# Attention pipeline one slot deeper, and W2's transforms round four banks, in a fused attention and feed-forward kernel

**Trace summary.** How to read it: one execution, slowest core, us unless ns; L and a number is a source line. 1 busy time by engine, 2 the same in 40 slices (tenths; PEclk the granted TensorE clock), 3 DMA queues, 4 the chain that set the end, 5 groups by cost and what they waited for, 6 DMA issues and landing times.

```text
span 3452.2 us, 38775 instructions; the slowest of 8 cores (3426.5 to 3452.2 us)
## 1 busy us (share of the span) xinstructions
PE 3080.0 (89%) x14560; PEld 1411.7 (41%) x14560; DVE 659.8 (19%) x1283; ACT 474.5 (14%) x954; POOL 170.6 (5%) x281
## 2 busy tenths in 40 slices
PE   5777789988888988888888999999699989899995
PEld 3444433333333433333333444444244434344442
DVE  2455212222222122222222110101000200200202
ACT  1333211111111111111111100000000100100101
POOL 0111100000000000000000000000000000000000
PEclk9978899999999999999999999999899999999998
DMA  7544367676667454555564322222455675864753
GB/s 161 102 111 98 66 138 164 141 158 138 160 148 166 118 165 138 154 149 167 149 165 138 94 63 51 52 60 57 155 172 152 216 245 160 255 213 147 254 154 128
DMA packets 168852, 493.72 MB, mean 143 GB/s; under 512 B 13792, under 2 KB 38624, under 8 KB 157920
## 3 DMA queue, kind: packets, MB, share of 16 engines
q1 hardware_dynamic: 131376, 315.07, 27.4%
q0 software_dynamic: 37296, 176.18, 25.6%
HBM read 482.80 MB, written 125.83 MB: 176 GB/s over the span
## 4 chain that ended last, share of the span: by engine, by line
PE 80%; DMA 8%; DVE 4%; issue 4%; ACT 3%; DVEq 0%; POOL 0%; SPq 0%; ACTq 0%; POOLq 0%
PE pF L567 25%; PE pF L529 24%; PE pF L536 24%; DMA w3t_b<-w 3%; DMA ring_b<-w2h 3%; PE pF L518 2%; PE pF L328 2%; DVE w2o_b L800 2%; ACT w2o_b L1009 1%; DMA w2a<-w2o_b 1%; DMA wallf_s<-wall 1%; DVE bns_s L665 1%; DMA w2i_b<-w 1%; PE pF L325 1%; DVE tmp_s L628 0%
## 5 line engine op out<-in xcount | busy, mean ns | idle before, releaser
L529 PE MATMUL pF<-xn2T_b,w1t_b 128*128 128x512 bf16 x4096 | 928.7, 380 | 6.3 <-DMA w3t_b<-w 5.2
L536 PE MATMUL pF<-xn2T_b,w3t_b 128*128 128x512 bf16 x4096 | 925.8, 379 | 0.0
L536 PEld LDWEIGHTS pF<-xn2T_b,w3t_b 128*128 128x128 bf16 x4096 | 400.8, 98 | 483.3
L529 PEld LDWEIGHTS pF<-xn2T_b,w1t_b 128*128 128x128 bf16 x4096 | 398.0, 98 | 470.9 <-issue 14.9
L567 PE MATMUL pF<-ring_b,hidA_b 128*128 128x512 bf16 x2048 | 448.2, 382 | 44.9 <-DMA ring_b<-w2h 44.9
L567 PE MATMUL pF<-ring_b,hidB_b 128*128 128x512 bf16 x2048 | 447.4, 382 | 12.8 <-DMA ring_b<-w2h 12.8
L817 DVE TENSOR_TENSOR hst_b<-silu_b,pF 128x512 bf16<-128x512 f32 x192 | 132.0, 688 | 1202.2 <-PE pF L536 1202.2
L567 PEld LDWEIGHTS pF<-ring_b,hidA_b 128*128 128x128 bf16 x2048 | 201.3, 98 | 291.6 <-issue 53.9
L1020 ACT ACTIVATE silu_b<-pF 128x512 f32<-128x512 f32 x256 | 152.9, 597 | 1176.3 <-PE pF L529 1176.2
L567 PEld LDWEIGHTS pF<-ring_b,hidB_b 128*128 128x128 bf16 x2048 | 201.4, 98 | 258.5 <-issue 20.1
L518 PE MATMUL pF<-w2i_b,hb_s 128*128 128x512 bf16 x512 | 165.8, 378 | 151.5 <-DVE w2o_b L800 94.3
(11 more groups left out here) (123 smaller groups left out, 1041.1 us busy)
## 6 DMA issues: line engine op xcount, KB each, us to landing
ring_b<-w2h SPq DMA_DIRECT2D x256, 512.0 KB, 4.1
w1t_b<-w POOLq DMA_DIRECT2D x64, 512.0 KB, 5.9
w3t_b<-w POOLq DMA_DIRECT2D x64, 512.0 KB, 9.5
w2i_b<-w POOLq DMA_DIRECT2D x64, 512.0 KB, 8.1
w2a<-w2o_b SPq DMA_DIRECT2D x64, 512.0 KB, 8.0
w2i_b<-w2a SPq DMA_DIRECT2D x64, 512.0 KB, 6.0
w2h<-w2o_b SPq DMA_DIRECT2D x64, 512.0 KB, 3.1
hidd<-hst_b SPq DMA_DIRECT2D x64, 384.0 KB, 8.9
```

The lines of the kernel that those rows point to most:

```text
L529: m = t.matmul(pG[j % 2][:], w1t[:, o + dt * 128:o + (dt + 1) * 128], xn2T[:, dt * TH + tb * 512:dt * TH + tb * 512 + 512], start=(dt == 0 ...
L536: m = t.matmul(pU[j % 2][:], w3t[:, o + dt * 128:o + (dt + 1) * 128], xn2T[:, dt * TH + tb * 512:dt * TH + tb * 512 + 512], start=(dt == 0 ...
```

**Starting point.**

| what | value |
|---|---|
| time, median of 3 | 3456.83 us (3453.84 to 3456.89) |
| the profiled execution's own time | 3453.96 us |
| its span, slowest core | 3452.2 us (cores: 3426.5 to 3452.2) |
| busy in the span | TensorE 3080.0 us (89%), VectorE 659.8 (19%), ScalarE 474.5 (14%) |
| 200 to 300 us (attention, second pass) | TensorE 74.67 us, VectorE 56.35, ScalarE 33.06 busy; granted clock 0.76 |
| 500 to 600 us (feed-forward, first stage) | TensorE 89.81 us busy; granted clock 1.00; DMA 0.66 |
| products of the weights' means, in the chain | 7.11 us, from 34.49 us on |
| loads of W2 rows, from issue to landing | 8.1 us median of 64 |

**Task.**

```python
# x: (4, 4096, 2048), K = 64, V = 128, H = 8192
def attn(x):                       # gated delta recurrence, over all tokens of a sequence
    q, k, v = x @ Wq, x @ Wk, x @ Wv
    beta, delta = sigmoid(x @ Wb + bb), softplus(x @ Wd + bd)
    # S = beta_t[:, None] * S + delta_t[:, None] * outer(k_t, v_t);  o_t = q_t @ S
    return scan(step, S0, (q, k, v, beta, delta)) @ Wo
def ffn(x):
    hidden = silu(x @ W1.T) * (x @ W3.T)
    return fwht(hidden) @ W2.T     # Walsh-Hadamard transform over H = 8192
x = x + layernorm(attn(layernorm(x)))
x = x + layernorm(ffn(layernorm(x)))
```

**Patch.** In the attention, products and evictions of tile T move to later slots: decay sums and the state one slot later in the first pass, the chunk's outputs and the normalised tokens one slot later in the second, which runs one slot longer. TensorE's projection is cut into pieces of two to four products with other work between them. VectorE scales q by its decay right behind k (`q_decay`); ScalarE copies the transposed q and k out of PSUM, and takes three of four copies of `xn2T`. The weights' means are taken from a bf16 copy; GpSimd subtracts them in half of the weights, and ScalarE and GpSimd centre Wo. The W2 transforms and the residual's products share banks 4 to 7 in turn, where each of the two kinds had a pair.

```diff
-    pG, pU, pW = (pF[0], pF[1]), (pF[2], pF[3]), (pF[4], pF[5])
-    pR = (pF[6], pF[7])
+    pG, pU, pW = (pF[0], pF[1]), (pF[2], pF[3]), pF[4:8]
...
+    side = []
+    for j in range(4 * NC):
+        side.extend(("transform", k) for k in transform_products(j))
+        if residual_product(j) is not None:
+            side.append(("residual", residual_product(j)))
+    side_slot = {what: i for i, what in enumerate(side)}
...
+    def bank_free(t, slot):
+
+        if slot < 4:
+            return
+        kind, k = side[slot - 4]
+        if kind == "residual":
+            t.wait_ge(s_ra1, k + 1)
+        elif k % 2 == 0:
+            t.wait_ge(s_twv, k // 2 + 1)
+        else:
+            t.wait_ge(s_twa, k // 2 + 1)
...
-            m = t.matmul(pSet[:, 0:384], one[:], wallfv[:, dt, :], start=(dt == 0),
+            m = t.matmul(pSet[:, 0:384], one[:], wbfv[:, dt, :], start=(dt == 0),
                          stop=(dt == NDT - 1))
...
-            if T >= 2:
-                state_product(T - 2)
-            proj(T, 0, 8)
-            if T >= 1:
-                decay_sums(T - 1)
+            if T >= 3:
+                state_product(T - 3)
+            proj(T, 0, 8)
+            if T >= 2:
+                decay_sums(T - 2)
             proj(T, 8, NDT)
...
+        for T in range(NT, 2 * NT + 3):
+            front, chk = T < 2 * NT, NT <= T - 1 < 2 * NT
+            out, back = NT <= T - 2 < 2 * NT, T - 3 >= NT
...
                 proj(T, 0, 2)
...
+            if out:
+                squares(T - 2)
+            if back:
+                normed(T - 3, 0)
+            if front:
+                proj(T, 2, 4)
+            if chk:
+                decay_sums(T - 1)
+            if front:
+                proj(T, 4, 6)
...
+            if back:
+                normed(T - 3, 1)
             if front:
+                proj(T, 6, 8)
+            if out:
+                output_transpose(T - 2)
+            if chk:
+                transposes(T - 1)
             if front:
+                proj(T, 8, 10)
+            if back:
+                normed(T - 3, 2)
+            if chk:
+                chunk(T - 1)
             if front:
+                proj(T, 10, 14)
+            if back:
+                normed(T - 3, 3)
...
+            if chk:
+                outputs(T - 1)
             if front:
+                proj(T, 14, NDT)
...
-            if k >= 2 and k % 2 == 0:
-                t.wait_ge(s_twv, k // 2)
-            if k >= 2 and k % 2 == 1:
-                t.wait_ge(s_twa, k // 2)
+            bank_free(t, transform_slot(k))
             o = (u % 2) * D + i * 512
-            t.matmul(pW[k % 2][:], (hb1 if u < 64 else hb2)[:], w2i[:, o:o + 512], start=True,
+            t.matmul(pW[transform_slot(k) % 4][:], (hb1 if u < 64 else hb2)[:], w2i[:, o:o + 512], start=True,
                      stop=True).then_inc(s_tw, 1)
...
+        def q_decay(T):
+            v.wait_ge(s_E, T + 1)
+            if T - 4 >= NT:
+                v.wait_ge(s_qt, T - 3 - NT)
+            v.tensor_tensor(ring4(qk, T, 128, 0, 64), ring4(tmp, T, 256, 0, 64),
+                            ring4(Ee, T, 130, 0, 64), OP.mult).then_inc(s_q, 1)
...
+        for T in range(1, NT + 1):
+            column_stats(T - 1)
+            if T >= 3:
+                state(T - 3)
+            scaled(T - 1)
+            if T < NT:
+                k_delta(T - 1)
+            if T >= 2:
+                k_decay(T - 2)
...
+        for T in range(NT + 1, 2 * NT + 3):
+            front, chk = T < 2 * NT, NT <= T - 1 < 2 * NT
+            out, back = NT <= T - 2 < 2 * NT, T - 3 >= NT
+            if chk:
+                scaled(T - 1)
+            if out:
+                sums(T - 2)
+            if front:
+                token_stats(T - NT, 0, 2)
+            if out:
+                variance(T - 2)
+            if chk:
+                k_delta(T - 1)
                 k_decay(T - 1)
+                q_decay(T - 1)
+            if out:
+                scaled_output(T - 2)
+            if back:
+                normed(T - 3, 0)
+            if front:
+                token_stats(T - NT, 2, 5)
+            if chk:
+                mask(T - 1)
                 state(T - 1)
```

More of the change, by code:

```diff
@@ L113, in build_nc @@
     bia = sb(ma, "bia_s", [128, 256], F32)
-    one = sb(ma, "one_s", [128, 128], F32)
+    one = sb(ma, "one_s", [128, 128], BF16)
     mean = sb(ma, "mean_s", [128, 384], F32)
@@ L124, in build_nc @@
     mb.close()
-    xo = sb(ma, "xo_s", [128, 4 * D], F32)
+    mb = ExitStack()
+    xo = sb(mb, "xo_s", [128, 4 * D], F32)
+    wbf = sb(mb, "wbf_s", [128, NDT * 384], BF16)
+    mb.close()
     ma.close()
@@ L172, in build_nc @@
     s_pini = sem("s_pini")
+    s_wbf = sem("s_wbf")
     s_mn = sem("s_mn")
+    s_wos = sem("s_wos")
     s_mne = sem("s_mne")
@@ L281, in residual_product, with transform_slot, residual_slot, means @@
         return None
+    side = []
[4 more added lines that the diff above has]
+    side_slot = {what: i for i, what in enumerate(side)}
+    def transform_slot(k):
+        return side_slot[("transform", k)]
+    def residual_slot(k):
+        return side_slot[("residual", k)]
+    def bank_free(t, slot):
[8 more added lines that the diff above has]
+            t.wait_ge(s_twa, k // 2 + 1)
     xn2v = xn2T.rearrange("p (dt t) -> p dt t", dt=NDT)
     wallv = wall.rearrange("p (dt f) -> p dt f", dt=NDT)
+    wbfv = wbf.rearrange("p (dt f) -> p dt f", dt=NDT)
     wallfv = wallf.rearrange("p (dt f) -> p dt f", dt=NDT)
+    def means(a, b):
+        return mean[:, a:b].unsqueeze(1).to_broadcast([128, 4, b - a])
     def xTs(T, dt):
@@ L312, in tensor_program @@
             if dt % 4 == 0:
-                t.wait_ge(s_wl[dt // 4], 16)
-            m = t.matmul(pSet[:, 0:384], one[:], wallfv[:, dt, :], start=(dt == 0),
+                t.wait_ge(s_wbf, dt // 4 + 1)
+            m = t.matmul(pSet[:, 0:384], one[:], wbfv[:, dt, :], start=(dt == 0),
                          stop=(dt == NDT - 1))
@@ L321, in proj @@
             for dt in range(lo, hi):
-                if T == 0 and dt % 4 == 0:
+                if T == 0 and dt in (0, 4):
                     t.wait_ge(s_wcv, 3 * (dt // 4 + 1))
+                if T == 0 and dt in (8, 12):
+                    t.wait_ge(s_wcp, 3 * (dt // 4 - 1))
                 if T < NT:
@@ L444, in normed @@
             else:
-                if (k - 3) % 2 == 0:
-                    t.wait_ge(s_xv, (k - 3) // 2 + 1)
+                if (k - 3) % 4 == 0:
+                    t.wait_ge(s_xv, (k - 3) // 4 + 1)
                 else:
-                    t.wait_ge(s_xa, (k - 3) // 2 + 1)
+                    t.wait_ge(s_xa, 3 * ((k - 3) // 4) + (k - 3) % 4)
             for q in range(4):
@@ L457, in normed @@
             m.then_inc(s_x, 1)
-        for T in range(NT, 2 * NT + 2):
-            front, mid, back = T < 2 * NT, NT < T <= 2 * NT, T - 2 >= NT
+        for T in range(NT, 2 * NT + 3):
+            front, chk = T < 2 * NT, NT <= T - 1 < 2 * NT
+            out, back = NT <= T - 2 < 2 * NT, T - 3 >= NT
             if front:
@@ L469, in tensor_program @@
                 proj(T, 0, 2)
-            if mid:
-                chunk(T - 1)
+            if T == NT:
+                state_product(T - 3)
+                decay_sums(T - 2)
+            if out:
[8 more added lines that the diff above has]
+                proj(T, 4, 6)
             if T == NT:
                 state_product(T - 2)
+                decay_sums(T - 1)
+            if back:
+                normed(T - 3, 1)
             if front:
[L475 to L479, removed]
-            if front:
-                proj(T, 6, 10)
-            if mid:
-                squares(T - 1)
+                proj(T, 6, 8)
[3 more added lines that the diff above has]
+                transposes(T - 1)
+            if front:
+                proj(T, 8, 10)
[3 more added lines that the diff above has]
+                chunk(T - 1)
             if front:
-                proj(T, 10, NDT)
+                proj(T, 10, 14)
+            if back:
+                normed(T - 3, 3)
             if T == NT:
                 state_product(T - 1)
-            if back:
-                normed(T - 2, 0)
-                normed(T - 2, 1)
+            if chk:
+                outputs(T - 1)
             if front:
[L492 to L504, removed]
+                proj(T, 14, NDT)
+        t.wait_ge(s_xv, NT)
+        t.wait_ge(s_xa, 3 * NT)
         def transform(k):
@@ L546, in tensor_program @@
                         t.wait_ge(s_sd, 1)
-                    if k >= 2:
-                        t.wait_ge(s_ra1, k - 1)
+                    bank_free(t, residual_slot(k))
                     n = k // 4
-                    t.matmul(pR[k % 2][:], opT[:, n * 128:(n + 1) * 128],
+                    t.matmul(pW[residual_slot(k) % 4][:], opT[:, n * 128:(n + 1) * 128],
                              woc[:, (k % 4) * 512:(k % 4 + 1) * 512], start=True,
```

(173 more changed lines are left out.)

**Outcome.** Faster: a run takes 6.8% less time than it did.

The changed kernel is faster: its time is 0.932 of the time before, 95% interval 0.9293 to 0.9347. The profiled execution took 3218.66 us.

A forecast was written before the change was run, and what follows sets the result against it. The prediction took TensorE to bound the feed-forward's first stage, where W2 is transformed. Savings of 125 + 25 + 40 = 190 us gave 3,267 us, with 8 in 10 between 3,225 and 3,335 us.

The forecast's parts named there:

- this mechanism: Feed-forward's first stage, W2 transforms: four banks end TensorE's 144 us of eviction waits, of which 125 us is saved.
- The 20 us given back: W2 transforms: part of the 144 us expected lost to W2 row loads with only about one slot to land.
- The second pass of the attention: Slot falls from 14.75 to 11 to 12 us, 45 to 60 us less; about 40 us saved after drain.
- one more slot of drain: Attention's second pass: the extra slot subtracted from the 45 to 60 us, leaving about 40 us saved.
- The start and the first pass: Attention: later decay sums, about 4.3 us left in the loop, bf16 means and Wo's sum save about 25 us together.
- the bf16 means of the weights and the sum over Wo: bf16 means instead of 7.11 us, and Wo's sum leaving VectorE: part of the 25 us saved with the first pass.
- The way to a slower kernel: VectorE's chain stretches second-pass slots to about 22 us, late W2 rows take back most of 144 us: 3,480 us; slower 0.02.
- the late W2 rows: Transforms, in the slower case: late loads of W2 rows take back most of the 144 us.

**Why the prediction was right in its mechanism and short in its size.**

**The main cause: W2's transforms no longer wait for their banks.** With two banks in turn, the third transform of a slot reused the bank of the first and TensorE waited for its eviction, 144 us in all between 400 and 1,900 us. With four banks this wait is 0.8 us, and with the four banks alone in the kernel before, the time fell by 142 us (to 0.9589 of it, 0.9561 to 0.9617). That is three fifths of the whole gain of about 235 us. The forecast named this mechanism and put it at 125 us, the wait less 20 us for loads that come late.

The 20 us given back came near what was measured, in part by luck: from the first to the last transform TensorE's waits for loads rose from 10.1 to 34.9 us. Only 8.2 us of the rise were for W2's rows, which the forecast had named; 16.6 us were for the next chunk's w1 and w3. What the forecast lacked is that a stall costs more than its wait. In the stretch of the transforms idle time fell by 120 us, as forecast, and TensorE's busy time by 20 us beside it (stretch, its length, PE, PEld, DVE, ACT and POOL busy, granted clock, DMA share, GB/s; before, then after):

```profile
391.70:1921.30 1529.60, 1375.38 (x6232) 606.11 (x6233) 322.57 (x489) 257.99 (x432) 87.13 (x165) 1.00 0.58 149
```

```profile
299.10:1687.90 1388.80, 1355.02 (x6233) 609.74 (x6234) 313.05 (x489) 248.94 (x432) 87.38 (x165) 1.00 0.64 164
```

The products are the same and the clock is 1.00 in both, so it isn't the clock. TensorE's timeline of one slot shows what it is (start, length, products; the wait in brackets). Before:

```profile
1004.15 0.59 PE L518 MATMUL pF<-w2i_b,hb_s 128*128 128x512 bf16 x2
1005.85 0.38 PE L518 MATMUL pF<-w2i_b,hb_s 128*128 128x512 bf16 x1 [1.11 <-DVE w2o_b L800]
1006.07 0.38 PE L529 MATMUL pF<-xn2T_b,w1t_b 128*128 128x512 bf16 x1
```

After:

```profile
1306.47 0.81 PE L563 MATMUL pF<-w2i_b,hb_s 128*128 128x512 bf16 x3
1307.12 3.62 PE L574 MATMUL pF<-xn2T_b,w1t_b 128*128 128x512 bf16 x16
```

Three transforms took 1006.07 - 1004.15 = 1.92 us from start to the next gate product, and take 0.65 us now: 1.27 us less, where the wait was 1.11 us. Products that follow each other overlap (0.22 us from start to start, 0.38 us long); the one that waited didn't, and 0.16 us was lost beside the wait. Spread over the 166 waits for evictions, the 20 us of busy time are 0.12 us each, by estimate.

**The second pass of the attention was mis-sized most, and this is the step that failed.** The forecast took a slot of 14.75 us, subtracted the 3.0 us for which TensorE waited for ld (the decays' logarithms), reached 11 to 12 us and, with one more slot of drain, counted 40 us. It left TensorE's busy time as it was and counted no wait but that for ld. In place of that the runs showed this: the slot's mean fell from 13.9 to 9.6 us, the pass by 69.3 us, and the drain grew by 4.7 us and not by a slot, which leaves 64.6 us. Only half of the 69.3 us is idle time: in windows of nearly the whole pass (143 to 360 us before, 113 to 262 us after) it fell from 57.6 to 23.1 us, and TensorE's busy time fell from 159.5 to 125.9 us for the same products, while the granted clock rose from 0.75 to 0.97 and the median of the 512-column projection fell from 466 to 379 ns. Scaled by the two clocks alone, the 159.5 us would be 123 us, by estimate, so the clock can account for the fall in busy time.

With the decay sums moved back to the start of TensorE's slot and all else left, the pass took 44.6 us longer, 2.8 us a slot. That is close to the 3.0 us of the forecast, but by luck: half of it is idle time (23.1 to 46.0 us) and half is busy time (125.9 to 146.1 us), at a clock of 0.81. With 16 needless products put into the wait, the clock was 0.94. So the gaps did lower the clock (these are means over a pass, in which it moves between 1.2 and 2.4 GHz). But the clock alone is not the gain: the kernel with the needless products was only 6 us shorter in this pass than the one with the bare wait, for then TensorE waited for o, which VectorE scales. The other 24.7 us of the pass lie between the kernel before and the one with the wait put back, 11.6 us of it in idle time and 13.4 us in busy time within such windows; which of the moved products made them was not tested.

The Trainium skill, "TensorE: Matmul & The Clock Gate", Part 1, says that half rate is the default state and that activity releases it. This case's clocks agree with that: 0.81 with the bare wait, 0.94 with products in it.

**The start and the first pass** were forecast at 25 us together and gave 17.0 + 11.9 = 28.9 us, near by luck. By the forecast's slots, 5.34 us falling to 4.3 us in 16 slots, some 17 us of the 25 lay in the first pass, whose wait for ld was to go. It went (17.9 us before, none after), but the pass gave 11.9 us, for other waits grew or came, among them 6.9 us for the prepared weights instead of 5.2, and 3.0 us for tokens. The start was left with some 8 us, for the bf16 means of the weights and the sum over Wo, and gave 17.0. The change also holds GpSimd's token loads back until the third of four parts of the weights has landed, and the forecast had no term for that. With these loads no longer held back the first projection began at 40.9 us and not at 28.7 us, so the order of the loads makes 12.2 us of the 17.0. The Trainium skill, "DMA: Bandwidth & Descriptors", section "SWDGE vs HWDGE vs iDMA", says that each DMA engine takes turns between the queues of the two kinds of issue. The weights' four parts, issued by SyncE, landing 13.3 us after issue (median) with the loads held and 24.0 us without, agree with it; the turns themselves no run here shows.

**The sum.** The terms 125, 25 and 40 us came out as 141, 29 and 65 us. All have the forecast's sign; the total of 190 us was 45 us short: 25 of it in the second pass, 16 in the transforms, 4 in the start and the first pass. The measured times, 3218.66 and 3222.74 us, lie just below the forecast range of 3,225 to 3,335 us. The way to a slower kernel, a second-pass slot of 22 us, did not come: the slot that holds the chain from scaling q and k to the mask takes 9.3 us, and the late W2 rows took back 8 us and not most of the 144.

**What to carry to other kernels.**

Count how many products go round a set of banks between two uses of one bank. Where it is fewer than one burst of the main loop issues, as with two banks for bursts of three here, TensorE can pay an eviction in every burst, and beside it the overlap that a stalled product loses (0.16 us in the stall shown). Four banks shared with the residual's products, in place of a pair for each, ended that here without a product more. When a wait in a chain of several engines is removed, look for the next wait before counting the gain, and count also what the granted clock does to the busy time. At the start, loads that are not needed yet can delay those that everything waits for.

**What the runs showed of the hardware.**

With waits of about 2.4 us, one in a slot of 12 us (36.4 us in 15 waits), the granted clock of the pass was 0.81, where the changed kernel had 0.97 (9.5 us of waits for ld in this pass); TensorE was busy 146.05 of 192 us. It was not the longest wait (6.1 us, near the start of the pass) alone: in stretches about a slot long, the rest of the pass (130.8 to 304.4 us) had a clock of 0.72 to 0.87, and in the changed kernel it was 1.00 in every such stretch from 134.8 to 259.6 us. Products whose results nobody reads raised the clock of the pass to 0.94, with TensorE busy 149.33 of 186 us. That gave no time that could be measured in the whole kernel: 0.9471 of the time before with and without them.

Token loads of 512 KB that GpSimd issued early, four of them no longer held back, delayed the weights' landing from 13.3 to 24.0 us (median of the four parts), nearly the 26.6 us of the kernel before.
